# First half of an octet's B transposes moved one slot later, behind the projection, and its copy behind ScalarE's tap

### What does this kernel compute?

```python
xBC = _silu(conv)                       # conv: 4 taps over proj = u @ W_in.T
x, Bm, Cm = jnp.split(xBC, [...])       # 32 heads: B, C of 64 rows each
L = jnp.exp(_segsum(A))
Y_diag = jnp.einsum('bclhn,bcshn,bhcls,bcshp->bclhp', C, B, L, X)
states = jnp.einsum('bclhn,bhcl,bclhp->bchpn', B, decay_states, X)
Y_off  = jnp.einsum('bclhn,bchpn,bhcl->bclhp', C, states, jnp.exp(A_cumsum))
Y = Y_diag + Y_off + D * X
```

### What was edited?

Half 0 of the B transposes leaves the end of the slot at v = 0 and stands in the slot at v = 1, right behind that slot's projection and ahead of its decay exponents and scores; half 1 keeps its place at the end of that slot. ScalarE copies half 0 in the slot at v = 1 too, behind the slot's tap (before: at the start of that slot, ahead of the tap). The list of jobs has the two halves behind each other, so the order in the banks changes where another job stood between them.

```diff
--- before.py
+++ after.py
@@ -53,8 +53,8 @@
     jobs = ["XH0+", "XH1+"] if n == SLOTS - 1 else [f"ZA{c}" for c in za_blocks(n)]
     q, v, tag = octet_of(n)
     if not (tag and first):
-        if v in (0, 1):
-            jobs.append(f"BT{q}{v}{tag}")
+        if v == 1:
+            jobs += [f"BT{q}0{tag}", f"BT{q}1{tag}"]
         if v in (2, 3):
             jobs.append(f"{'ST' if v == 2 else 'SX'}{q}{tag}")
     if n == NEXT:
@@ -1082,6 +1082,9 @@
 
             def heads_and_octets(n, i):
 
+                ii, q, v, tag = octet(n, i)
+                if v == 1:
+                    b_transposes(ii, q, 0, i, tag)
                 if n % QH:
                     for head in early_heads(n, i):
                         decay_exponents(*head)
@@ -1093,9 +1096,8 @@
                 if i < PAIRS:
                     for c in za_blocks(n)[1:]:
                         project_za(i, c)
-                ii, q, v, tag = octet(n, i)
-                if v in (0, 1):
-                    b_transposes(ii, q, v, i, tag)
+                if v == 1:
+                    b_transposes(ii, q, 1, i, tag)
                 if v == 2:
                     chunk_states(ii, q, i, tag)
                 if v == 3:
@@ -1295,10 +1297,16 @@
             def take_octet(n, i):
 
                 ii, q, v, tag = octet(n - 1, i)
-                if v in (0, 1):
-                    copy_out(b_tok[:, v], take(f"BT{q}{v}{tag}", i)[:])
+                if v == 1:
+                    copy_out(b_tok[:, 1], take(f"BT{q}1{tag}", i)[:])
                 if v == 2:
                     copy_out(st_x[:], take(f"ST{q}{tag}", i)[:, 0:2 * P])
+
+            def take_first_b(n, i):
+
+                ii, q, v, tag = octet(n, i)
+                if v == 1:
+                    copy_out(b_tok[:, 0], take(f"BT{q}0{tag}", i)[:])
 
             def squares(i):
                 wait_taken(act, "YH1-", i + 1)
@@ -1326,6 +1334,7 @@
                     if n < XT:
                         newest_tap(i, 2 * n)
                     newest_tap(i, seq(n), n)
+                    take_first_b(n, i)
                     for head in early_heads(n, i) if n % QH else []:
                         decays(*head)
                     if n % QT in (1, 2):
@@ -1349,6 +1358,7 @@
                 for head in last_heads(n, PAIRS):
                     decays(*head)
                 take_octet(n, PAIRS)
+                take_first_b(n, PAIRS)
                 if n in (1, 2):
                     silu_pairs(PAIRS - 1, QUADS - 1, n - 1)
                 for head in early_heads(n, PAIRS):
```

### What does the profiler show before the change?

The page is one execution under the profiler, slowest core; times in us unless marked ns, Lnnn a source line. Parts: engine busy times, 40 slices in busy tenths (PEclk is TensorE's granted clock), DMA queues, the critical chain, the costliest instruction groups (busy, mean ns, idle before and its releaser), DMA issues.

```text
span 1278.4 us, 26461 instructions
## 1 busy us (share of the span) xinstructions
PE 1143.3 (89%) x10320; PEld 891.5 (70%) x10320; DVE 1032.6 (81%) x1910; ACT 780.6 (61%) x1158; POOL 483.8 (38%) x551
## 2 busy tenths in 40 slices
PE   3789989998998899899989998999899889999995
PEld 2566767676776676667666776677667668899994
DVE  5878978888988898888988898899888854776573
ACT  3377567656766666666666666666666762554552
POOL 2032313522261226132613160326032526667756
PEclk9899999999999999999999999999999988999998
DMA  7000000100000001000100010001000031113111
GB/s 236 8 2 3 17 9 3 35 18 9 19 19 17 9 19 31 6 9 19 35 2 9 18 35 6 4 19 35 8 3 18 20 123 34 50 56 94 50 34 50
DMA packets 33035, 38.06 MB, mean 30 GB/s; under 512 B 2676, under 2 KB 31508, under 8 KB 32400
## 3 DMA queue, kind: packets, MB, share of 16 engines
q1 hardware_dynamic: 32480, 35.33, 9.0%
q0 software_dynamic: 432, 1.05, 0.5%
HBM read 28.24 MB, written 9.18 MB: 29 GB/s over the span
## 4 chain that ended last, share of the span: by engine, by line
PE 48%; ACT 20%; DVE 17%; issue 10%; POOL 3%; DMA 1%; SPq 1%; ACTq 0%; POOLq 0%; DVEq 0%
PE p_proj L880 17%; DVE bc L1626 7%; ACT bc L1226 6%; PE p_proj L266 6%; ACT bc L1217 5%; PE p_y L1000 4%; PE p_g L984 3%; ACT L1226 3%; PE p_d L970 3%; PE p_g L266 3%; PE p_t L1058 2%; DVE decay L1632 2%; PE p_t L880 2%; ACT decay L1255 2%; PE p_t L1021 2%
## 5 line engine op out<-in xcount | busy, mean ns | idle before, releaser
L1626 DVE SCALAR_TENSOR_TENSOR bc<-p_proj,cw,bc 128x510 f32<-128x510 f32 (+2 forms) x768 | 562.1, 741 | 120.3 <-ACT bc L1217 113.0
L1393 POOL TENSOR_SCALAR_AFFINE_SELECT decay<-decay 128x512 f32<-128x512 f32 x256 | 165.9, 650 | 625.4 <-ACT decay L1255 625.4
L1217 ACT ACTIVATE bc<-p_proj,cb,cw 128x512 f32<-128x512 f32 x256 | 198.4, 775 | 244.6 <-PE p_proj L880 244.6
L880 PE MATMUL p_proj<-xh_hi,w_hi 128*128 128x512 f32 x544 | 242.4, 446 | 22.9 <-DVE bc L1626 12.8
L880 PE MATMUL p_proj<-xh_hi,w_lo 128*128 128x512 f32 x544 | 217.0, 399 | 0.0
L880 PE MATMUL p_proj<-xh_lo,w_hi 128*128 128x512 f32 x544 | 216.4, 398 | 0.0
L1255 ACT ACTIVATE decay<-p_d 128x512 f32<-128x512 f32 x256 | 151.9, 593 | 72.1 <-PE p_d L970 71.7
L1632 DVE TENSOR_TENSOR decay<-p_g,decay 128x512 f32<-128x512 f32 x256 | 174.4, 682 | 11.0 <-PE p_g L984 10.9
L984 PE MATMUL p_g<-bc 64*128 64x128 f32 x2048 | 153.0, 287 | 16.1 <-DVE decay L1632 15.5
L984 PEld LDWEIGHTS p_g<-bc 64*128 64x128 f32 x2048 | 129.5, 190 | 52.4 <-issue 51.6
L880 PEld LDWEIGHTS p_proj<-xh_hi,w_hi 128*128 128x128 f32 x544 | 103.8, 191 | 68.5 <-DVE bc L1626 23.3
(11 more groups left out here) (168 smaller groups left out, 2084.8 us busy)
## 6 DMA issues: line engine op xcount, KB each, us to landing
bc<-w_tiles SPq DMA_DIRECT2D x4, 1088.0 KB, 11.7
x_in<-u SPq DMA_DIRECT2D x8, 512.0 KB, 3.9
z_raw<-u SPq DMA_DIRECT2D x8, 512.0 KB, 4.3
x_dram<-u_norm SPq DMA_DIRECT2D x8, 512.0 KB, 3.2
x_in<-x_dram SPq DMA_DIRECT2D x8, 512.0 KB, 3.9
bc<-x_dram SPq DMA_DIRECT2D x8, 512.0 KB, 4.9
out<-bc SPq DMA_DIRECT2D x8, 512.0 KB, 3.2
d_mov<-cs_dram SPq DMA_DIRECT2D x64, 12.0 KB
```

What stands on the lines that cost most here:

```text
L880: r = nc.tensor.matmul(out, x, y, start=(k == 0 and m == 0), stop=(last and m == 2))
L1217: nc.scalar.activation(dst, p_proj[m % 2][:], ACT.Identity, bias=cb[:, m:m + 1], scale=cw[:, m, TAPS - 1:TAPS]).then_inc(s_tap3, 1)
L1393: pool.affine_select(out=v, in_=v, compare_op=ALU.is_ge, fill=0.0, base=0, pattern=[[0, NBC], [1, P]], channel_multiplier=-1).then_inc(s_m ...
L1626: nc.vector.scalar_tensor_tensor(out=d3[:, :, shift:], in0=src[:, :, :SEQ - shift], scalar=cw[:, m, w:w + 1], in1=d3[:, :, shift:], op0=AL ...
```

### What were the times without the change?

| what | value |
|---|---|
| time, median of 3 runs | 1280.36 us (1279.25 to 1280.53) |
| profiled execution: its time, its span | 1280.18 us, 1278.4 us |
| TensorE (PE) busy | 1143.3 us, 89% |
| VectorE (DVE) busy | 1032.6 us, 81% |
| ScalarE (ACT) busy | 780.6 us, 61% |
| GpSimd (POOL) busy | 483.8 us, 38% |
| granted TensorE clock, mean | 0.981 |
| chain that ended last | PE 48%, ACT 20%, DVE 17%, issue 10% |
| B transposes (L1021), 256 on PE | 42.0 us busy, 26.6 us idle before them |

### What did the forecast say?

TensorE was taken to pace the octet's first slots, waiting 25.7 us in 31 waits for ScalarE's SiLU before half 0. The terms, 3.0 - 2.2 = +0.8 us, gave 1281.2 us, range 1275.5 to 1285.0 us.

### Did it help?

The edit hardly moved the run time (+0.31%).

| | before | after |
|---|---|---|
| time, median of 8 runs each | 1280.44 us (1279.25 to 1282.32) | 1284.38 us (1282.81 to 1287.47) |
| ratio, 95% interval | | 1.0031 (1.0021 to 1.0042) |
| profiled execution: time, span | 1280.18, 1278.4 us | 1282.81, 1281.1 us |
| granted TensorE clock of it | 0.981 | 0.982 |

The account below looks back on a forecast made before the run.

Parts of the forecast that it names:

- Slot 26: Next projection, held by VectorE's last tap of the tile two back, starts 0.27 us sooner; about 2.2 us won in 8 passes.
- Slot 10: Half 0 leaves the early x transposes' wait for a later SiLU; its 0.38 us joins TensorE's path, costing about 3.0 us.
- Slots 18 and 2: Half 1's wait for the y transposes' bank (18) and TensorE's 2.18 us wait for ScalarE's exponents (2) give 0 each.
- The way to a faster kernel: VectorE's next tap 0.5 us sooner, last taps earlier, slots 18 and 26 win most of 0.83 us: about 10 us, to 1270 us.
- The sum of +0.8 us: Whole kernel: slot 10's cost of 3.0 us less slot 26's gain of 2.2 us, slots 18 and 2 at 0.
- the likeliest case: Whole kernel: no measurable change, the same time within 0.2%, chance 0.45.
- slower by over 0.2%: Whole kernel: a time above the band of the same within 0.2%, chance 0.28; faster had 0.27.

### Why the time rose by more than predicted

**Main cause.** Before the change, half 0 of the B transposes ran while TensorE could do nothing else that mattered: it stood there for ScalarE's SiLU, and the work behind it was held by other engines anyway. Moved behind the projection, the same 0.4 us of transposes stand ahead of the scores, on the way that sets the pace. The seven passes after the first took 873.18 us instead of 869.57, 3.61 us more, and the medians differ by 3.9. Compared at full granted clock, a pass took 125.09 us instead of 124.53, with slot 10 alone moved 124.91 and with slot 26 alone 124.71. With three of the four transposes of half 0 left out of the changed kernel, and the copies and the bank order as changed, these passes took 870.20 us; the same cut in the old order gave 869.72, that is, nothing against the whole kernel before (at full clock both took 124.53 us a pass). So half 0 was free where it stood, and is not where it stands now. The fastest execution of each kernel says the same: 1279.2 us before, 1282.8 changed, 1280.2 with the cut in the changed kernel and 1279.6 with the cut in the old one. The medians do not: with the cut the changed kernel kept a median of 1284.4 us, as eight of its twelve executions ran at a granted clock of 0.974 or 0.975, and none of these was traced.

**Slot 26: the step that failed.** The prediction took 0.27 us a pass off for the earlier start of the next projection and stopped there, -2.2 us in 8 passes. It did not charge the transposes that then follow, as it had in slot 10, and it did not ask what comes next on TensorE: the scores of slot 27 need VectorE's product of slot 26. In the kernel before SiLU (L1226), ScalarE's tap (L1217), VectorE's tap (L1626), the product (L1632), the scores (L984) and projection 28 stand so in the timeline:

```profile
619.36 2.00 ACT L1226 ACTIVATE bc<-bc 128x1024 f32<-128x1024 f32 x2
...
621.27 0.77 ACT L1217 ACTIVATE bc<-p_proj,cb,cw 128x512 f32<-128x512 f32 x1
...
622.07 0.75 DVE L1626 SCALAR_TENSOR_TENSOR bc<-p_proj,cw,bc 128x510 f32<-128x510 f32 x1 [0.46 <-ACT bc L1217]
...
622.74 0.68 DVE L1632 TENSOR_TENSOR decay<-p_g,decay 128x512 f32<-128x512 f32 x1
...
623.57 1.16 PE L984 MATMUL p_g<-bc 64*128 64x128 f32 x16
...
626.44 0.50 PE L880 MATMUL p_proj<-xh_hi,w_hi 128*128 128x512 f32 x1
```

The product ends at 623.42 and the scores start 0.15 us later, the same distance as when they visibly wait for it (625.08 to 625.23 in the old kernel with three of the four transposes left out). In each of the passes 2 to 8 the distance is 0.15 us, so the product held the scores already. It comes behind a tap of ScalarE that stands behind the same SiLU, so starting the projection sooner could bring nothing: the cut old kernel started it 0.24 us sooner and lost 0.24 us in the next step. Moved, the transposes overfill the room that the earlier start makes: the step before shrank by 0.26 us, the one behind grew by 0.40, and the scores start 0.27 us behind the product in six of the seven passes. With this octet alone moved, the seven passes took 1.08 us more. The sum with this term mended, 3.0 + 1.1 = 4.1 us, is close to what was measured (3.9), in part by luck: in the fastest trace the first of the eight passes lost nothing (124.87 us against 124.98).

**Slot 10: right.** The prediction had 0.38 us a pass, 3.0 in all, because the early x transposes wait for a later SiLU in either order. The step grew by 0.36 us, and with this octet alone moved the seven passes took 2.75 us more, which is most of the loss. Here too the scores stood 0.15 us behind the product before the change; behind the moved transposes they stand at 0.47.

**Slots 18 and 2: right.** The prediction put both at 0. Behind slot 18 the projection won 0.95 us and the next step lost 0.98, as half 1 now waits for its bank until VectorE has read the y transposes. Behind slot 2 the step from projection 3 to 4 grew by 0.43 us and the wait for ScalarE's exponents gave it back; the slots 3 to 6 together changed by -0.03 us.

**The way to a faster kernel did not come.** The prediction saw a chance that ScalarE's tap of slot 27, with no copy ahead of it, would let VectorE end its last taps sooner. The projection of slot 27 still starts right behind a last tap, with 1.03 us of TensorE's idle time ahead of it, and that tap belongs to slot 25, ahead of the moved copy. The tap of slot 27 did come 0.25 us sooner behind its projection (2.42 us before, 2.17 after), but projection 29, the one that needs that tile's bank, had not waited for it (VectorE's last tap ended at 627.90 us and the projection started at 628.93 in the kernel before), and the step from projection 28 to 29 stayed at 2.49 us.

**Range and chances.** 1284.4 us lies in the range (1275.5 to 1285.0), near its upper end; the likeliest case, no measurable change, was wrong, and slower by over 0.2% had 0.28. The sum of +0.8 us has the right sign, but a fifth of the size; that the range holds the time is due to its width.

**The general rule behind the failed step.** The wait list's 25.7 us named SiLU as what ended TensorE's waits. The Trainium skill (Perfetto Trace Analysis, Optimization Strategy) advises to find the gaps on the engine in question and the semaphore that ends them; the trace agrees that SiLU ended these, but behind the gap in slot 26 the scores were held by VectorE's product at the same time, and moving the work out of all the gaps won nothing.

**Open.** Executions at a lower granted clock differ by up to 3.8 us in the traces of the changed kernel (1282.81 to 1286.57 us), outside the seven passes. The kernel before stayed within 1279.2 to 1281.7 us in 29 executions at clocks of 0.975 to 0.982 (1282.3 us at most in the eight of the first comparison). Why it shows no such spread, and whether the change has part in that, was not settled: no trace of it at a low clock was taken. The old order does not prevent it: with three of the four transposes of half 0 left out of the old kernel, three of eleven executions took 1284.6 to 1285.0 us at a clock of 0.974.

### What carries over to other kernels?

Work that runs inside a wait is free there; before it is moved to shorten that wait, look for what holds the engine's next two jobs, and charge the moved work at its new place in every slot. A wait that the profile names is worth only the distance to the second-latest arrival behind it, and a cut version (part of the work left out) shows that distance directly. Compare a repeated stretch pass by pass, and passes of the same granted clock with each other: here ten passes at full clock agreed within 0.05 us (125.07 to 125.12) between executions whose whole times differed by 3.8 us.

### What did the runs show of the hardware?

The granted clock falls to one half, 1.2 of 2.4 GHz, for short times also in the middle of the busy passes, behind stretches in which TensorE had little to do. In the profile of the kernel before, by stretch (busy us of TensorE, its weight loads, VectorE, ScalarE and GpSimd, then the granted clock, the DMA's share and its GB/s):

```profile
537.80:541.30 3.50, 1.19 (x24) 1.05 (x25) 3.10 (x6) 3.47 (x6) 0.65 (x1) 1.00 0.00 0
541.30:544.70 3.40, 3.40 (x13) 2.41 (x10) 3.33 (x6) 0.49 (x2) 0.63 (x1) 0.50 0.02 5
```

TensorE was busy for 1.19 of 3.5 us, and the clock was 0.50 in the next 3.4 us. The Trainium skill (TensorE: Matmul & The Clock Gate, Part 1) says that the slow state is the default and that activity releases the clock; the trace agrees in the direction. But the same 1.65 of 4 us of work ahead of slot 11 of the first pass was followed by a clock of 1.00 in one execution and 0.51 in another. What a fall costs depends on where it stands. In the passes 2 to 7 a pass with one took 0.3 us more than a pass without (124.82 against 124.53 us in the kernel before, 125.41 against 125.09 in the changed one). In the first pass the one behind slot 10 cost about 2 us: 127.32 us with it, 125.36 in a trace whose other falls in that pass stand at the same times.
